# A two-layer cross-attention and expert kernel: another order of work in the first pair, and key refills in two halves

**Profile.** How to read it: one execution, slowest core, us unless ns; L and a number is a source line. 1 busy time by engine, 2 the same in 40 slices (tenths; PEclk the granted TensorE clock), 3 DMA queues, 4 the chain that set the end, 5 groups by cost and what they waited for, 6 DMA issues and landing times.

```text
span 740.8 us, 16606 instructions
## 1 busy us (share of the span) xinstructions
PE 690.4 (93%) x6441; PEld 572.7 (77%) x6441; DVE 502.5 (68%) x1263; ACT 329.1 (44%) x659; POOL 294.5 (40%) x224
## 2 busy tenths in 40 slices
PE   5899999998999999999997999989998899999998
PEld 4677788874578888988894667767666788999998
DVE  4787888887863323410468888878888777767465
ACT  2122122126853212221676777767787452332323
POOL 2332333427942322421434787777878100000000
PEclk9999999999999999999999999999999999999999
DMA  9979000005865965561553897777780000000000
GB/s 291 353 224 72 26 26 26 27 25 143 204 184 128 202 223 153 196 190 15 113 123 70 157 186 158 166 135 161 153 158 6 3 1 14 1 26 1 26 13 26
DMA packets 65610, 81.54 MB, mean 110 GB/s; under 512 B 32018, under 2 KB 55154, under 8 KB 64226
## 3 DMA queue, kind: packets, MB, share of 16 engines
q1 hardware_dynamic: 62434, 72.68, 41.8%
q0 software_dynamic: 2816, 3.67, 2.6%
q10 hardware_dynamic: 288, 4.19, 1.3%
HBM read 60.45 MB, written 19.31 MB: 108 GB/s over the span
## 4 chain that ended last, share of the span: by engine, by line
PE 66%; DVE 11%; ACT 8%; DMA 6%; issue 5%; POOL 3%; SPq 0%; DVEq 0%; POOLq 0%
PE psum L1197 7%; PE psum L857 6%; PE psum L1182 6%; PE psum L2467 6%; PE psum L1637 5%; PE psum L188 4%; ACT probs L1870 4%; PE psum L2167 4%; PE psum L2154 3%; PE psum L347 3%; PE psum L2126 3%; PE psum L889 2%; PE psum L1645 2%; DMA kpk<-kparts_d 2%; PE psum L1658 2%
## 5 line engine op out<-in xcount | busy, mean ns | idle before, releaser
L1961 DVE TENSOR_REDUCE mx<-psum 112x2 f32<-112x750 f32 x128 | 113.1, 924 | 8.1 <-PE psum L2126 7.6
L1870 ACT ACTIVATE probs<-psum 125x448 f32<-125x448 f32 x192 | 91.1, 558 | 19.5 <-PE psum L2154 19.0
L857 PE MATMUL psum<-w_parts,c_parts 128*125 128x512 f32 x288 | 74.4, 410 | 9.6 <-DVE w_parts L625 7.4
L1777 POOL TENSOR_TENSOR half_sum<-probs 125x896 f32<-125x896 f32 x30 | 62.5, 2083 | 34.1 <-ACT probs L1870 34.1
L857 PEld LDWEIGHTS psum<-w_parts,c_parts 128*125 128x125 f32 x288 | 53.7, 190 | 24.4 <-DVE w_parts L625 7.4
L2154 PE MATMUL psum<-qpk,kpk 128*128 128x112 bf16 x768 | 60.8, 213 | 6.7 <-ACT probs L1870 5.3
L2126 PE MATMUL psum<-kpk,qpk 96*128 96x375 bf16 x256 | 62.7, 327 | 3.9 <-DVE mx L1961 2.2
L2154 PEld LDWEIGHTS psum<-qpk,kpk 128*128 128x128 bf16 x768 | 45.4, 98 | 26.4 <-issue 10.0
L1783 POOL TENSOR_TENSOR tile_sum<-half_sum,probs 125x896 f32<-125x896 f32 x30 | 62.9, 2095 | 2.4
L1479 ACT ACTIVATE ctx_all<-psum,cols 128x448 f32<-128x448 f32 (+1 forms) x40 | 22.4, 561 | 80.8 <-PE psum L1645 80.8
L1036 ACT ACTIVATE hT<-psum,b 128x224 f32<-128x224 f32 x64 | 25.2, 444 | 74.4 <-PE psum L1182 74.4
(11 more groups left out here) (239 smaller groups left out, 1442.3 us busy)
## 6 DMA issues: line engine op xcount, KB each, us to landing
we<-in_we SPq DMA_DIRECT2D x6, 2048.0 KB, 9.0
kparts_d<-kp SPq DMA_DIRECT2D x16, 562.5 KB, 5.3
kpk<-kparts_d SPq DMA_DIRECT2D x16, 562.5 KB, 6.2
ctx_all<-in_ctxT SPq DMA_DIRECT2D x16, 375.0 KB, 4.4
kpk<-kparts_d SPq DMA_DIRECT2D x16, 375.0 KB, 7.0
we<-in_we ACTq DMA_DIRECT2D x2, 2048.0 KB, 13.5
kpk<-kparts_d SPq DMA_DIRECT2D x16, 187.5 KB, 4.4
qparts_d<-qp SPq DMA_DIRECT2D x16, 168.0 KB, 3.7
```

The costliest lines, as they stand in the source:

```text
L857: ins = pe.matmul(banks[B_KV[t]][0:KT, :], parts_of[:, x, k, t * KT:(t + 1) * KT], w_parts[:, k, w], start=(k == 0 and (x, w) == SPLIT[0]) ...
L1777: pool.tensor_tensor(half_sum[:, m], probs[:, m, 0], probs[:, m, 1], ALU.add)\
L1870: act.activation(probs[:, m, t, g * HU * SQ:(g + 1) * HU * SQ], banks[B_ST[u % 3]][0:KT, 0:HU * SQ], ACT.Exp, scale=SCALE)\
L1961: dve.tensor_reduce(mx[:, n % 2, MAX_AT + 2 * j:MAX_AT + 2 * j + 2], psum[0:SQ, first:first + 2, 0:SK], AX.X, ALU.max)\
```

**Timings so far.**

| what | us |
|---|---|
| median of 3 runs (lowest, highest) | 741.38 (738.87, 742.71) |
| the profiled execution | 742.66 |
| its span | 740.8 |
| TensorE (PE) busy | 690.4 (93%) |
| VectorE (DVE) busy | 502.5 (68%) |
| ScalarE (ACT) busy | 329.1 (44%) |
| GpSimd (POOL) busy | 294.5 (40%) |
| share of the chain that ended last: PE, DVE, ACT, DMA | 66%, 11%, 8%, 6% |

**Reference program.**

```python
# B, S, D, H = 16, 112, 256, 16; context: 16 x 375 x 256; HD = 16
x = x + L0_xattn(layernorm(x), ctx)   # Q K^T V without softmax, out projection, residual, layernorm
x = x + L0_ffn(layernorm(x))          # 8 experts, each takes its best 224 of 1792 tokens
x = x + L1_xattn(layernorm(x), ctx):  # softmax attention
    Q, K, V = query @ Wq.T + bq, ctx @ Wk.T + bk, ctx @ Wv.T + bv     # split in 16 heads
    weights = softmax(Q @ K^T / sqrt(HD));  return (weights @ V) @ Wo.T + bo
x = x + L1_ffn(layernorm(x))          # 8 experts with low-rank adapters on shared weights, two per token
```

**Modification.** In the first pair, TensorE multiplies a tile of zeros by itself three times as soon as VectorE has written the zeros. The first row tile is then taken in an order of its own, each matmul waiting only for the parts that it reads. Both rounds of keys and values go ahead of the transposition of the queries; VectorE evicts the first three tiles before it makes the queries. The bias rows of keys and values (a part of `rows0`) are loaded ahead of the second context; the rest of `rows0` is loaded behind the other constants. One wait of GpSimd on an early sum is dropped. The refills of `kpk` are issued by halves of the heads: those of the first eight heads after the first half of the transposed scores of step n, those of the other eight when the whole refill was issued before.

```diff
+FIRST_TILE = ((0, 0, 0), (0, 1, 0), (0, 0, 1), (1, 0, 0), (1, 1, 0), (1, 0, 1))
+FIRST_SPLITS = ((2, 4), (4, 5))
+WARM_UP = 3
...
-    kpk_in = [sem(ctx, f"kpk_in{s}", 48) for s in range(AHEAD)]
+    kpk_in = [sem(ctx, f"kpk_in{s}", 48 * KC) for s in range(AHEAD)]
...
-    def load_keys(sp, b, r):
+    def load_keys(sp, b, r, m):
 
-        s, at = b % AHEAD, sum(range(r + 1, NR + 1)) * HD
-        sp.dma_start(kpk[at:at + r * HD, s].rearrange("p (m h) k -> p m (h k)", m=KC),
-                     kparts_d[b].rearrange("m r d h k -> (r d) m (h k)")[0:r * HD]).then_inc(kpk_in[s].sem, 16)
+        s, at, heads = b % AHEAD, sum(range(r + 1, NR + 1)) * HD, H // KC
+        sp.dma_start(kpk[at:at + r * HD, s, m * heads:(m + 1) * heads].rearrange("p h k -> p (h k)"),
+                     kparts_d[b, m].rearrange("r d h k -> (r d) (h k)")[0:r * HD]).then_inc(kpk_in[s].sem, 16)
...
         sp.dma_start(x_all[:, groups0[0]], d["x"][:, groups0[0]]).then_inc(x_in[0].sem, 16)
+        sp.dma_start(bkv, d["rows0"][:, 0:2 * D]).then_inc(x_in[0].sem, 16)
         context(1)
         for dst, name in consts:
             sp.dma_start(dst[:], d[name]).then_inc(loaded.sem, 16)
+        sp.dma_start(rows0[:, 2 * D:], d["rows0"][:, 2 * D:]).then_inc(rows_in.sem, 16)
...
+        dve.memset(xinT[:], 0.0).then_inc(w_split.sem, 1)
         dve.memset(mhalf[:], -0.5)
         low(0, 0)
...
+            sooner = 0 if tail_of is not None else NKT
+            for n in range(sooner):
+                biased(n)
             if tail_of is not None:
                 dve.wait_ge(qT_ps.sem, qT_ps.at(tail_of))
                 dve.wait_ge(res_done.sem, res_done.at(tail_of, 1))
+            else:
+                dve.wait_ge(loaded.sem, loaded.at(len(consts), 0))
+                dve.wait_ge(rstd0_done.sem, rstd0_done.at(0))
...
-        pe.wait_ge(w_split.sem, w_split.at(0))
-
-        def keys_values(i, s):
+        pe.wait_ge(w_split.sem, w_split.at(0, 1))
+        for n in range(WARM_UP):
+            pe.matmul(banks[B_XT][:, 0:KC * 2 * SQ], xinT[:, 0, 0:128], xinT[:], start=True, stop=True)
+
+        def first_tile():
+
+            parts_of = c_parts[:, 0].rearrange("p x (k c) -> p x k c", k=KC)
+            pe.wait_ge(high_done.sem, high_done.at(0))
+            for n, (k, x, w) in enumerate(FIRST_TILE):
+                if (x, w) == (1, 0) and k == 0:
+                    pe.wait_ge(low_done.sem, low_done.at(0))
+                pe.wait_ge(w_split.sem, w_split.at(0, FIRST_SPLITS[k][w]))
+                ins = pe.matmul(banks[B_KV[0]][0:KT, :], parts_of[:, x, k, 0:KT], w_parts[:, k, w],
+                                start=(n == 0), stop=(n + 1 == len(FIRST_TILE)))
+            ins.then_inc(kv_ps.sem, 1)
...
         def body(i, tail):
-            keys_values(i, 0)
             if not tail:
+                first_tile()
+            keys_values(i, 0, first=not tail)
+            if not tail:
+                keys_values(i, 1)
                 pe.wait_ge(loaded.sem, loaded.at(len(consts), 0))
             pe.wait_ge(q_done.sem, q_done.at(i))
             pe.wait_ge(a_done.sem, a_done.at(i, 0))
             turn(banks[B_T], q_sb, qT_ps)
-            keys_values(i, 1)
+            if tail:
+                keys_values(i, 1)
...
             if n + AHEAD < B:
+                sp.wait_ge(st_ps.sem, st_ps.at(n, UNITS // KC))
+                for r in (1, 3, 2):
+                    load_keys(sp, n + AHEAD, r, 0)
                 sp.wait_ge(st_ps.sem, st_ps.at(n))
                 load_queries(n + AHEAD)
-                load_keys(sp, n + AHEAD, 1)
+                load_keys(sp, n + AHEAD, 1, 1)
                 for r, u in ((3, 1), (2, 2)):
                     sp.wait_ge(st_ps.sem, st_ps.at(n + 1, u))
-                    load_keys(sp, n + AHEAD, r)
+                    load_keys(sp, n + AHEAD, r, 1)
```

More of the change, by code:

```diff
@@ L226, in two_layer_kernel @@
         wkv0_in = sem(ctx, "wkv0_in", 16)
-        w_split = sem(ctx, "w_split", 2 * KC)
+        rows_in = sem(ctx, "rows_in", 16)
+        w_split = sem(ctx, "w_split", 1 + 2 * KC)
         high_done = sem(ctx, "high_done")
@@ L257, in two_layer_kernel @@
         head0 = Chain(ctx, nc, "head0", 2)
-        consts = [(rows0, "rows0"), (ident, "c_ident"), (wq0, "wq0"), (cols, "cols"), (amask, "c_amask"),
+        consts = [(ident, "c_ident"), (wq0, "wq0"), (cols, "cols"), (amask, "c_amask"),
                   (wo0, "wo0"), (wg0, "wg0")]
@@ L430, in _ @@
         act.wait_ge(wkv0_in.sem, wkv0_in.at(0))
+        act.wait_ge(w_split.sem, w_split.at(0, 1))
         for k in range(KC):
@@ L524, in _ @@
         power0(0)
-        pool.wait_ge(loaded.sem, loaded.at(len(consts), 0))
         def ahead(i, par):
@@ L544, in sums @@
             pool.tensor_tensor(total[:], x1[:], xin[:], ALU.add).then_inc(total_done.sem, 1)
+        pool.wait_ge(rows_in.sem, rows_in.at(0))
         ahead(0, 0)
@@ L603, in statistics0 @@
             head0.step(g)
-            dve.wait_ge(x_in[g].sem, x_in[g].at(0))
+            dve.wait_ge(x_in[g].sem, x_in[g].at(0 if g else 1))
             for b in group:
@@ L623, in _ @@
         for k in range(KC):
-            dve.wait_ge(w_split.sem, w_split.at(0, 2 * k + 1))
+            dve.wait_ge(w_split.sem, w_split.at(0, 2 * k + 2))
             dve.tensor_tensor(w_parts[:, k, 1], wkv0[:, k], w_parts[:, k, 0].bitcast(F32), ALU.subtract)\
@@ L628, in _, with biased @@
         low(0, 1)
-        dve.wait_ge(loaded.sem, loaded.at(len(consts), 0))
-        dve.wait_ge(rstd0_done.sem, rstd0_done.at(0))
         def body(i, par, tail_of, more=True):
+            def biased(n):
+                s, t = divmod(n, NKT)
+                dve.wait_ge(kv_ps.sem, kv_ps.at(i, n + 1))
+                dve.tensor_tensor(kv[:, s, t], banks[B_KV[t]][0:KT, :], bkv[0:KT], ALU.add)\
+                    .then_inc(kv_done.sem, 1)
+            sooner = 0 if tail_of is not None else NKT
+            for n in range(sooner):
+                biased(n)
             if tail_of is not None:
@@ L643, in body @@
                 stats.step(tail_of)
[L644 to L648, removed]
+            for n in range(sooner, 2 * NKT):
+                biased(n)
                 if tail_of is not None:
@@ L846, in _, with keys_values @@
     def _(pe):
-        pe.wait_ge(w_split.sem, w_split.at(0))
-        def keys_values(i, s):
+        pe.wait_ge(w_split.sem, w_split.at(0, 1))
[11 more added lines that the diff above has]
+            ins.then_inc(kv_ps.sem, 1)
+        def keys_values(i, s, first=False):
             pe.wait_ge(low_done.sem, low_done.at(2 * i + s))
             parts_of = c_parts[:, s].rearrange("p x (k c) -> p x k c", k=KC)
-            for t in range(NKT):
+            for t in range(int(first), NKT):
                 pe.wait_ge(kv_done.sem, kv_done.at(i, s * (t + 1)))
@@ L1004, in two_layer_kernel @@
     found_all = Chain(ctx, nc, "found_all", 3)
-    out_bias_done = sem(root, "out_bias_done")
     B_F, B_IDX, B_RT, B_OUT = [0, 1, 2, 3], 4, 5, [6, 7]
@@ L1014, in _ @@
             for r in (3, 2, 1):
-                load_keys(sp, b, r)
+                for m in range(KC):
+                    load_keys(sp, b, r, m)
         with sp.Fori(0, E0 // 2 - 1) as i:
@@ L1132, in _ @@
             find(0, s)
-        dve.tensor_tensor(rows1[0:SQ, 0:D], rows1[0:SQ, 0:D], banks[B_IDX][0:SQ, 128:128 + D], ALU.add)\
-            .then_inc(out_bias_done.sem, 1)
+        dve.tensor_tensor(rows1[0:SQ, 0:D], rows1[0:SQ, 0:D], banks[B_IDX][0:SQ, 128:128 + D], ALU.add)
         for s in range(2):
@@ L1767, in ahead @@
                 pool.wait_ge(x3_done.sem, x3_done.at(b - 2))
-            elif b == 0:
-                pool.wait_ge(out_bias_done.sem, out_bias_done.at(0))
             pool.tensor_tensor(xb1[:, b % 2], x_all[:, b], rows1[0:SQ, 0:D], ALU.add).then_inc(xb1_done.sem, 1)
@@ L1907, in statistics @@
             g = next(g for g, part in enumerate(GROUPS) if 2 * i < part.stop)
-            dve.wait_ge(x2_in[g].sem, x2_in[g].at(1 if g < 2 else 0))
+            dve.wait_ge(x2_in[g].sem, x2_in[g].at((2, 1, 0, 0)[g]))
             for b in pair:
```

**Effect.** New time over old: 0.9948, so faster.

| | us |
|---|---|
| after, median of 20 runs (lowest, highest) | 738.91 (734.97, 743.82) |
| before, median of the 20 runs beside them | 743.70 (738.39, 748.48) |
| ratio, 95% interval | 0.9948 (0.9924 to 0.9973) |
| the profiled execution after, its span | 739.74, 737.9 |

The kernel became 0.52% faster; 0.0052 x 743.7 gives 3.9 us, with 2.0 to 5.7 by the interval. (The ratio is close to that of the means, 739.33 and 743.25 us; the two medians alone would give 0.9936.) The time lies inside the range that was given.

A forecast was written before the change was run, and what follows sets the result against it. The prediction took TensorE to set the pace at both places touched, the start and the key refills. From 741.4 us it took 0.8 for the start and 3.5 for the refills, giving 737.1 us, range 733.5 to 740.5.

The forecast's parts named there:

- 0.8 from the start: First pair: second round 2.2 us sooner, less 1.4 us for the open transposition, leaves 0.8 us gained.
- The refill term: Second attention: some 4.5 us hang on late keys; half of each refill leaving half a step earlier was counted as 3.5 us.
- the loss is larger than the wait: Second attention: a late key empties a step's pipeline; the step with the long wait took 14.22 us against 10.97 undisturbed.
- The 0.42 us of the next step: Second attention: the step after the long one took 11.39 us, 0.42 us more than undisturbed, counted as late keys.
- The waits of 2.2 and 1.5 us: Second attention: TensorE's waits for key refills before the change, read as 2.2 and 1.5 us.
- The way the refills come sooner: Key refills: half of each leaves half a step earlier, so the last transfers have half the bytes behind them in the queue.
- The failed step: After the first pair: the 0.8 us gained at the start stays, since the later pairs are chained to it.
- The local sum: First pair: second round 2.2 us sooner, minus an estimated 1.4 us of open transposition and copy, leaves 0.8 us.
- what stands open behind it: First pair: the transposition of the queries and its copy, now behind the second round, cost an estimated 1.4 us.
- the full pace of the first round: First pair: after work on zeros, the first 18 matmuls run at the second round's pace, 1.8 us shorter than 6.25 us.

**Why the prediction was right in its time and wrong in some of its steps.**

**The main cause of the gain is the refills of the keys.** With the refills by halves alone, on the old first pair, the kernel took 739.97 us against 742.62, a ratio of 0.9962 (0.9941 to 0.9983), and TensorE's waits for keys were gone; with the new first pair alone it took 742.82, a ratio of 1.000 (0.997 to 1.003). The whole change has 0.9948 (0.9924 to 0.9973), about 3.9 us. Forecast were 4.3 us: 3.5 from the refills and 0.8 from the start. Timed alone these are 2.8 us (1.3 to 4.4) and nothing clear of noise (2.2 us either way), so it is partly luck that the sum came so near.

**The refill term held in size, but not for the reason given.** It took two steps, 3.25 and 0.42 us longer than a plain one, as the price of late keys, and said that the loss is larger than the wait because the pipeline of a step empties. In the long step of the kernel before, TensorE stood 1.48 us for keys; after that its matmuls ran slowly:

```profile
488.99 0.56 PE L2126 MATMUL psum<-kpk,qpk 96*128 96x375 bf16 x2 [1.48 <-DMA kpk<-kparts_d]
...
491.23 2.05 PE L2167 MATMUL psum<-probs,vz 125*32 125x112 f32 x48
...
503.50 1.17 PE L2167 MATMUL psum<-probs,vz 125*32 125x112 f32 x40 [0.21 <-issue]
```

The granted clock (the third number from the end) fell there:

```profile
488.00:490.00 2.00, 1.01 (x5) 0.74 (x6) 0.00 (x0) 0.04 (x1) 1.92 (x2) 0.82 0.82 161
490.00:492.00 2.00, 2.00 (x38) 1.52 (x40) 1.72 (x3) 1.59 (x4) 0.85 (x2) 0.50 0.13 21
492.00:494.00 2.00, 2.00 (x59) 1.60 (x48) 0.40 (x1) 0.88 (x2) 0.00 (x0) 0.82 0.00 0
```

From these three stretches an estimated 1.7 us were lost to the clock (2 us times 0.18, 0.50 and 0.18); with the wait that makes 3.2 of the 3.25 us. With the new first pair alone the longest stop for keys was 1.18 us, the clock stayed at 1.00, and the step was 12.32 us long, 1.35 over a plain one. The 0.42 us of the next step were no late keys: TensorE stopped for 0.21 us within a batch of 48 products, with no releaser in the profile ("issue"). The waits of 2.2 and 1.5 us are those of the weight loads and of the matmuls, which overlap, so they don't add up. After the change no matmul on the key tile waits for a transfer, and twelve steps take 134.1 us instead of 139.3. Not all of these 5.2 us are late keys: two other long steps before, 12.15 and 11.75 us, hold stops of 0.90 and 0.41 us of the "issue" kind and no wait for keys.

**The way the refills come sooner was told too narrowly.** The forecast said that half of each refill leaves half a step earlier. With the transfers only cut in two, all issued at the old times, the kernel took 741.18 us against 742.62, a ratio of 0.9967 (0.9943 to 0.9991), and the weight loads' wait for keys was 0.6 us, where whole transfers had 2.2 before and 2.7 with the new first pair alone. In a second profile with late halves it was 1.4 us; in four with the early halves it was 0. In these profiles the cut does part of it and the earlier start the rest. How much of the time is due to each the runs don't tell apart.

**The failed step is that the start's gain stays because the later pairs are chained to it.** The local sum was near: 0.8 us forecast, 1.34 us measured at the last product of pair 0 (24.74 against 26.08 us). The second round began 2.66 us sooner (2.2 forecast), and what stands open behind it took 1.32 us back (1.4 forecast). That is one profile against one: this product began between 25.18 and 26.19 us in five profiles with the old first pair and at 24.56, 24.74 and 25.94 in three with the new, 0.6 us sooner in the mean. But the pairs are also chained to a store. SyncE issues all context loads and three tables before the first store of `z`; one table, 56 KB almost wholly in packets under 512 B, takes 13.5 us, and the store behind it landed only by 68.7 us before and 70.4 us after. VectorE waits for it (3.20 us before, 6.23 after), the queries of pair 3 wait for VectorE, and TensorE for those. A start that is 1.34 us sooner only waits longer; pair 3 began its products 1.67 us later, as the store landed later too. Whether the new order of loads makes it land later, or chance did, is not shown. The Trainium skill, in "DMA: Bandwidth & Descriptors", section Specifications, puts the least size of a transfer for full rate at 512 B; the table's rate, 56 KB in 13.5 us or about 4 GB/s, agrees in direction.

With the stores of two pairs put ahead of the tables that wait was gone, pair 3 began at 80.47 us instead of 86.99, and the kernel took 734.33 us against 742.62, a ratio of 0.9877 (0.9835 to 0.9918, four runs). There a lead of 1.14 us at pair 0 over the same kernel with the old first pair was still 1.15 us at pair 3. But with the old first pair that move of the stores, on top of the early halves, changed the ratio only from 0.9962 to 0.9952, though pair 3 began 4.48 us sooner. So the store is what swallowed the lead by pair 3; how much of either reaches the end stays open.

**The wait cost a second time, in the clock.** TensorE stood 3.73 us for pair 3's queries; the granted clock was 0.66 in the 4 us from 70 us, which hold most of that wait, and 0.50 (1.2 GHz) in the next 4 us, and a round of 18 matmuls took 6.41 us instead of 4.4. The kernel before had stood only 0.71 us there, and its clock stayed at 1.00. The Trainium skill, in "TensorE: Matmul & The Clock Gate", section What's actually happening, says that the slow state is the default and activity releases it; the rows agree.

**The work on zeros helped in two of three profiles.** The forecast took the full pace of the first round for granted. In the profile after, the zeros ended as the weights landed, and the round took 4.65 us instead of 6.25. With the stores put ahead of the tables as well, TensorE stood 1.31 us behind the zeros, the clock stayed at 1.00, and the round again took 4.65 us. With the new first pair alone the weights came later in that execution: TensorE stood 2.27 us, the granted clock fell to 0.50, and the product of pair 0 came only 0.14 us sooner than before. The clock of the kernel before reads 1.00 in its slow first round; but its pace, 4 matmuls in each us from 8 to 11 us, is that of the run whose clock read 0.50 (4, 4 and 3), while the kernel after started 6 in each us from 8 to 10 us. The zeros were not timed apart from the new order of matmuls and loads.

**What to carry to other kernels.**

A gain at the start of a chain is worth nothing until the next thing that the chain meets has been looked at: here a store that stood behind a small table with tiny packets. Look at transfers that free a buffer and stand behind tables that nobody needs yet: moving them ahead brought pair 3 forward by 1.6 to 6.5 us in three kernels, and the time down by 0.1 to 0.7%. Late refills may be helped by cutting them alone, before any reordering. And a wait of TensorE should be priced with the slow clock that may follow it: here 1.48 us of waiting made a step 3.25 us longer, and 1.18 us without the slow clock made one 1.35 us longer.

**What the runs showed of the hardware that was not expected.**

- A 56 KB table (14,675 packets under 512 B in its stretch) took 13 us to land, and a 224 KB store issued behind it 12.5 us; ahead of it the first two such stores took 4.0 and 2.4 us.
- The same store was waited for differently in kernels with the same first pair: 3.20 us before, 3.89 us with the refills alone, 1.57 us with late halves. The issue of the last contexts ended at 54.0, 54.2 and 51.5 us in these three, which is more than a gain of 1 us at the start.
- Stretches with a lower granted clock fell in different places in each profile (70 to 78, 400 to 410 and 600 to 605 us after; 170 to 175 and 488 to 494 before). They moved single stages by 0.5 to 2 us, as much as half of the change itself, so a single profile does not price the change.
- Not every stop of TensorE was followed by a lower clock: behind 1.18 us for keys and 1.31 us after the zeros it stayed at 1.00; behind 1.48, 2.27 and 3.73 us it fell to 0.50.
- Twice TensorE stopped for 2.1 to 2.3 us within a batch of products, with nothing in the profile to release it, at the same step of two kernels with the old first pair and early halves, after 37 of 48 products. The kernel before stopped at the same place, for 0.41 us. The cause is open.
